# Edge-weighted graph layer: selections behind the aggregate's addition, attribute chain one turn sooner, GpSimd gathers all of the last half

## The chip, the cores and the metric

The kernel runs on one core of a Trainium2 chip. The metric is device time in microseconds of one execution; lower is better. Lines such as L436 are lines of the kernel file before the change.

## The reference, cut to what matters

3125 nodes with 96 features, 103125 edges sorted by destination, 17 attributes per edge, all float32.

```python
h = maximum(layernorm(x), 0)                      # 3125 x 96
w = relu(edge_attr @ W1.T + b1) @ W2.T + b2       # 103125 x 96, one row per edge
msg = w * h[src]                                  # rows of h gathered by edge
agg = segment_sum(msg, dst, num_segments=3125)
out = x + relu(h @ Ws.T + bs + agg @ Wn.T + bn)
```

## The kernel before

Edges are cut into 806 tiles of 128. Four tiles are a block (202 blocks, numbered 0 to 201), four blocks a half (halves 0 to 50, 16 tiles each; the last half has only six tiles, 800 to 805, in blocks 200 and 201), two halves a unit, two units a pair. Every engine runs the same sequence of turns, one turn per block, written out by hand, with semaphores between the engines. The turns 0 to 3 of a half are called q = 0 to 3.

How the rows `h[src]` reach a tile has three ways. Of the 16 tiles of a half, GpSimd gathers 13 with one indirect DMA each (`gather`, L436). TensorE builds the other three ("pegs") by multiplying `h_part` with 0/1 selection matrices `pick`, which VectorE makes (`picks`, L860), and VectorE evacuates them (`evacuate`, L886). In every fourth half one of GpSimd's tiles is instead fetched by 128 single-row DMAs into `row_sb`, 80 from SyncE's queue and 48 from ScalarE's (`row_gathers`, L278), spread over a pair's turns, and then copied into place by one DMA of SyncE (`deliver`, L343 to L348). This happens in 12 groups: 11 tiles of earlier halves, and in the last pair the very last tile, 805. GpSimd gathers 647 tiles in all. Every gather of a half needs the half's index tile (`idx`, SyncE, L335) and the buffer that the half two before it used, which is free after that half's last message.

The attribute chain of a half splits `edge_attr` into three bfloat16 parts in `stack`: `attr_hi` (ScalarE, L504, in turn q = 2 of the half two before), `attr_r` (VectorE, L833, in the middle of turn q = 3), `attr_mid` (ScalarE, L509, turn q = 3), `attr_lo` (VectorE, L839, early in the next turn q = 0). Then SyncE transposes `stack` into `stackT` by DMA (`transpose`, L357), from which TensorE computes layer 1 (L636).

A block then runs: layer 1 (TensorE L636), `relu` (ScalarE L516), layer 2 (TensorE L647), `message` (VectorE L878, multiplies by the gathered rows), `scatter` (TensorE L659, with one-hot matrices of VectorE, L893), `aggregate` (VectorE L906, adds a 32-column window to `aggT`). TensorE's turn s holds layer 1 of block s+1, layer 2 of s-1 and the scatter of s-2, with peg products between them. VectorE's turn s holds message s-1, `one_hot`, the first group of selections (three or four), `window` (a register load), the second group (three), and the addition for block s-2.

Once per unit 125 output nodes are finished: `chunk` copies 125 columns of `aggT`, TensorE's `final` (L626, L628) multiplies, `finish` (VectorE L958) adds `x`, and the rows are stored. The last of these 25 runs after block 201: copy L1012, `final`, `finish`, and a store of 125 rows from SyncE (L403).

## Time and profile before

| | |
|---|---|
| runs | 866.24 us median of 3 (864.61 to 868.24) |
| profiled execution | 866.4 us, of which the span of the instructions is 864.6 us |
| mean granted TensorE clock | 0.978 of 2.4 GHz |
| busy | TensorE 792.9 us (92%), VectorE 574.7 (66%), GpSimd 639.2 (74%), ScalarE 225.6 (26%) |

The span counts from the first to the last instruction. Busy time leaves out register, branch and semaphore instructions and the issuing of DMAs by SyncE and ScalarE, so an engine whose work is a row of DMAs with an issue gap after each can be fully occupied at a busy share well under 100%.

### The profile page before, as it was taken

To read this page: it belongs to the slowest core of one execution; us is meant where nothing else is said; L and a number is where in the kernel's file an instruction comes from. 1 tells how busy PE (TensorE), PEld (TensorE's weight loads), DVE (VectorE), ACT (ScalarE), POOL (GpSimd) and SP (SyncE) were. 2 spreads that over 40 slices of the span, in tenths; PEclk is the share of its full clock that TensorE was granted. 3 is DMA by queue.
4 is the path that set the end of the run, shared out by engine and by line. 5 is a ranking of instruction groups with operands and counts; after the bars stand their busy time and mean duration, and the time that the engine had idled before them with its cause. 6 is when DMAs were issued, how large, how long until landed. Compare 5 with 4: busy or idle time off the path is not lost.

```text
span 864.6 us, 28051 instructions
## 1 busy us (share of the span) xinstructions
PE 792.9 (92%) x7240; PEld 711.2 (82%) x7240; DVE 574.7 (66%) x2285; ACT 225.6 (26%) x355; POOL 639.2 (74%) x663
## 2 busy tenths in 40 slices
PE   0479999999899999899999999899999899999995
PEld 0469888889798889798889888798888798898885
DVE  7667667576567776567776666576766576676763
ACT  2722122222122222122222222122222122222221
POOL 4777777777777777777777777777777777777772
PEclk9989999999999999999999999999999899999997
DMA  7633443453453453453453463354353344354351
GB/s 196 125 76 81 101 103 85 98 107 84 84 116 87 92 109 85 82 115 89 91 111 85 82 119 86 82 107 97 80 118 86 82 98 102 87 105 99 83 110 32
DMA packets 161585, 83.41 MB, mean 96 GB/s; under 512 B 137111, under 2 KB 150282, under 8 KB 161512
## 3 DMA queue, kind: packets, MB, share of 16 engines
q1 hardware_dynamic: 136536, 49.55, 26.9%
q0 software_dynamic: 20704, 31.84, 17.3%
q10 hardware_dynamic: 4272, 1.38, 0.7%
q14 instruction: 68, 0.56, 0.2%
q8 instruction: 5, 0.08, 0.0%
HBM read 52.97 MB, written 2.40 MB: 64 GB/s over the span
## 4 chain that ended last, share of the span: by engine, by line
POOL 43%; issue 21%; PE 17%; SPq 8%; DMA 7%; DVE 2%; DVEq 0%; POOLq 0%; ACT 0%
POOL gathered L436 43%; PE ps_g L676 10%; SPq L278 5%; PE ps_l L647 4%; DMA gathered<-h_rows,idx 3%; DMA stackT<-stack 3%; PE ps_ag L659 2%; SPq L271 1%; PE ps_l L636 1%; SPq L357 1%; DMA x_sb<-x_in 1%; DVE msg L878 0%; DMA h_rows<-h_sb 0%; SPq L335 0%; DVE pick L860 0%
## 5 line engine op out<-in xcount | busy, mean ns | idle before, releaser
L436 POOL DMA_INDIRECT gathered<-h_rows,idx x647 | 630.4, 974 | 202.6 <-issue 195.0
L676 PE MATMUL ps_g<-h_part,pick 125*128 125x288 bf16 x3675 | 689.0, 288 | 13.4 <-DVE gathered L886 12.4
L676 PEld LDWEIGHTS ps_g<-h_part,pick 125*128 125x128 bf16 x3675 | 362.4, 117 | 42.2 <-DVE gathered L886 28.0
L647 PE MATMUL ps_l<-w_sb,relu 97*128 97x96 f32 x1616 | 292.5, 264 | 0.0
L647 PEld LDWEIGHTS ps_l<-w_sb,relu 97*128 97x128 f32 x1616 | 268.0, 194 | 21.8
L860 DVE TENSOR_SCALAR pick<-srcx 125x384 bf16<-125x384 f16 x1250 | 265.9, 278 | 7.0 <-issue 5.9
L659 PEld LDWEIGHTS ps_ag<-hot,msg 128*96 128x96 f32 x1616 | 231.5, 165 | 25.7 <-DVE msg L878 5.1
L516 ACT ACTIVATE relu<-ps_l 96x512 f32<-96x512 f32 x202 | 120.3, 595 | 487.3 <-PE ps_l L636 393.5
L878 DVE TENSOR_TENSOR msg<-ps_l,gathered 128x384 f32<-128x384 f32 x202 | 112.2, 555 | 193.1 <-PE ps_l L647 184.4
L659 PE MATMUL ps_ag<-hot,msg 128*96 128x32 f32 x1616 | 224.9, 222 | 5.0 <-DVE msg L878 5.0
L636 PE MATMUL ps_l<-stackT,w_s 122*96 122x512 bf16 x202 | 79.0, 391 | 26.1 <-DMA stackT<-stack 25.7
L886 DVE TENSOR_REDUCE gathered<-ps_g 128x96 f32<-128x288 f32 x147 | 65.7, 447 | 20.4 <-issue 20.4
L509 ACT CAST stack<-nat_r 128x816 bf16<-128x816 f32 x52 | 45.8, 881 | 122.4 <-DVE nat_r L833 122.4
L893 DVE TENSOR_TENSOR hot<-local,iota_f 128x128 f32<-128x128 f32 x202 | 57.5, 284 | 0.0
L636 PEld LDWEIGHTS ps_l<-stackT,w_s 122*96 122x96 bf16 x202 | 25.0, 124 | 34.2 <-issue 28.6
L504 ACT CAST stack<-nat 128x816 bf16<-128x816 f32 x52 | 45.2, 869 | 0.0
L958 DVE SCALAR_TENSOR_TENSOR fin_sb<-ps_l,x_sb 125x96 f32<-125x96 f32 x25 | 6.4, 257 | 51.8 <-PE ps_l L647 44.2
L906 DVE TENSOR_TENSOR aggT<-aggT,ps_ag 96x32 f32 x202 | 34.9, 173 | 1.7 <-PE ps_ag L659 1.4
L839 DVE TENSOR_TENSOR stack<-nat_r,stack 128x272 bf16<-128x272 f32 x51 | 22.7, 446 | 2.1 <-ACT stack L509 0.4
L833 DVE TENSOR_TENSOR nat_r<-nat,stack 128x272 f32<-128x272 f32 x52 | 22.5, 432 | 1.3 <-ACT stack L504 1.3
L847 DVE TENSOR_SCALAR srcx<-srcb,first 125x384 f16<-125x384 int32 x50 | 23.1, 462 | 0.0
L609 PE MATMUL ps_l<-dstf,ones 1*128 1x204 f32 x2 | 1.0, 604 | 17.1 <-DVE dstf L811 17.1
(71 smaller groups left out, 116.8 us busy)
## 6 DMA issues: line engine op xcount, KB each, us to landing
row_sb<-h_rows SPq DMA_DIRECT2D x960, 0.4 KB
gathered<-h_rows,idx POOLq DMA_INDIRECT x647
srcb<-src_rows SPq DMA_DIRECT2D x51, 187.5 KB
row_sb<-h_rows ACTq DMA_DIRECT2D x576, 0.4 KB
nat<-attr_half SPq DMA_DIRECT2D x53, 136.0 KB
out_rows<-fin_sb ACTq DMA_DIRECT2D x24, 46.9 KB
x_sb<-x_in SPq DMA_DIRECT2D x1, 1050.0 KB
idx<-src_half SPq DMA_DIRECT2D x52, 8.0 KB
```

The source lines that it names most:

```text
L436: pool.indirect_dma_start(g_sb[k][:, j, :], None, h_dram[:, :], bass.IndirectOffsetOnAxis(ap=idx_sb[k][:, j:j + 1], axis=0)).then_inc(gath ...
L504: a.copy(stack[k][:, :, 0:3 * ED].rearrange("p t (n f) -> p t n f", n=3), nat[k][:, :, :].unsqueeze(2).broadcast_to([P, HTILES, 3, ED])).t ...
L509: a.copy(stack[k][:, :, 3 * ED:6 * ED].rearrange("p t (n f) -> p t n f", n=3), nat_r[:, :, :].unsqueeze(2).broadcast_to([P, HTILES, 3, ED] ...
L516: a.activation(r_sb[s % RBUFS][0:D, :], ps_l1[s % 2][0:D, :], ACT.Relu).then_inc(relu_done, 1)
L636: mm(ps_l1[s % 2][0:D, :], w1_s[:, :], stackT[k][0:KS, q * BLOCK:(q + 1) * BLOCK, :].rearrange("k t e -> k (t e)"), start=True, stop=True) ...
L647: last = mm(ps_l2[s % 2][:, j * D:(j + 1) * D], r_sb[s % RBUFS][:, j * TILE:(j + 1) * TILE], w2_sb[:, :], start=True, stop=True)
L659: last = mm(ps_ag[s % 2][0:D, 0:WIN], msg[s % 2][:, j, :], hot[s % 2][:, j, :], start=(j == 0), stop=(j == BLOCK - 1))
L676: last = mm(ps[:, 0:NPARTS * D], pick[k][:, c, at * TILE:(at + 1) * TILE], h_part[:, c].rearrange("p n f -> p (n f)"), start=(c == 0), sto ...
L860: last = v.tensor_scalar(pick[k][:, c, cols], srcx[k][:, cols], float(c), None, ALU.is_equal)
L878: v.tensor_tensor(msg[s % 2][:, :, :], ps_l2[s % 2][:, 0:BLOCK * D].rearrange("p (j f) -> p j f", j=BLOCK), g_sb[k][:, q * BLOCK:(q + 1) * ...
L886: v.tensor_reduce(g_sb[k][:, HTILES - PEG[k] + j, :], ps_g[peg_bank(k, j)][:, 0:NPARTS * D].rearrange("p (n f) -> p f n", n=NPARTS), AX.X, ...
L893: v.tensor_tensor(hot[s % 2][:, :, :], local[:, bass.ds(b * BLOCK, BLOCK)].unsqueeze(2).broadcast_to([P, BLOCK, WIN]), iota_f[:, 0:WIN].un ...
```

## The change

1. VectorE's turn: the second group of selections goes behind the aggregate's addition (and the register load ahead of it).
2. Attribute chain one turn sooner: `attr_hi` in q = 1, `attr_r` at the very end of q = 2, `attr_mid` in q = 2, `attr_lo` at the very end of q = 3.
3. The row group of the last pair is dropped: GpSimd gathers six instead of five tiles in the last half (648 in all), SyncE and ScalarE fetch no single rows in the last pair (which is written out of their loops for that), `deliver` and the message's wait for it at the end go.
4. The last `final` waits for the last addition and reads `aggT` in place; the copy L1012 and its waits go.
5. The last store is split in two: 112 rows from SyncE's queue, 13 from ScalarE's.

```diff
-ROW_TILES = [(2 * u + 1) * HTILES + ROW_J for u in range(3, UNITS, PAIR)] + [TILES - 1]
+ROW_TILES = [(2 * u + 1) * HTILES + ROW_J for u in range(3, UNITS, PAIR)]
+ROW_GROUPS = len(ROW_TILES)
@@ SyncE, pair(v)
+                rows = not (known(v) and v == ROW_GROUPS)
+                slots = ROW_SLOTS if rows else [None] * len(ROW_SLOTS)
+                if rows:
+                    sp.dma_start(row_idx[:, :], row_src[:, bass.ds(TILE * v, TILE)]).then_inc(row_idx_in, 16)
...
-            with sp.Fori(1, UNITS // PAIR) as v:
+            with sp.Fori(1, ROW_GROUPS) as v:
                 pair(v)
-            deliver(UNITS // PAIR, 0, ROW_LAST)
+            pair(ROW_GROUPS)
...
-            sp.dma_start(out[(NC - 1) * NP:NC * NP, :], fin_sb[:, :]).then_inc(row_io, 16)
+            sp.dma_start(out[(NC - 1) * NP:(NC - 1) * NP + 112, :], fin_sb[0:112, :]).then_inc(row_io, 16)
@@ GpSimd
-            gather(UNITS, 0, TILES - UNITS * UNIT * BLOCK - 1)
+            gather(UNITS, 0, TILES - UNITS * UNIT * BLOCK)
@@ ScalarE, turn
+                if q == 1 and not last:
+                    attr_hi(u + 1, k)
                 if q == 2 and not last:
-                    attr_hi(u + 1, k)
-                if q == 3 and not last:
                     attr_mid(u + 1, k)
@@ ScalarE, end
+            act.wait_ge(fin_done, NC)
+            act.dma_start(out[(NC - 1) * NP + 112:NC * NP, :], fin_sb[112:NP, :]).then_inc(row_io, 16)
@@ TensorE, final
+                if known(c) and c == NC - 1:
+                    pe.wait_ge(agg_done, BLOCKS)
+                    mm(ps_fin, aggT[:, c * NP:(c + 1) * NP], wn_sb[:, :], start=False, stop=True).then_inc(fin_ps, 1)
@@ VectorE, message
-                if known(u) and u == UNITS and s == ROW_LAST // BLOCK:
-                    dve.wait_ge(row_copied, 16 * len(ROW_TILES))
@@ VectorE, turn
-                if q == 0 and more:
-                    attr_lo(nu, nk)
-                if q == 3 and more:
-                    attr_r(u + 1, k)
+                if known(u) and u == 0 and s == 0:
+                    attr_lo(0, 1)
                 if before:
                     one_hot(pu, ps)
                 if more:
                     picks(nu, nk, q, 0)
                 if adds:
                     at = window(qu, qs)
-                if more:
-                    picks(nu, nk, q, 1)
                 if s == CHUNK_S + 1 and not (known(u) and u == 0):
                     dve.wait_ge(chunk_done, u)
                 if adds:
                     aggregate(qu, qs, at)
+                if more:
+                    picks(nu, nk, q, 1)
                 if s == CHUNK_S and not (known(u) and u == 0):
                     chunk(u - 1)
+                if q == 2 and more:
+                    attr_r(u + 1, k)
+                if q == 3 and more:
+                    attr_lo(u + 1, k)
@@ VectorE, end
-            dve.wait_ge(agg_done, BLOCKS)
-            dve.wait_ge(fin_ps, NC - 1)
-            v.tensor_copy(agg_chunk[:, :], aggT[:, (NC - 1) * NP:NC * NP]).then_inc(chunk_done, 1)
```

## Rows read from the trace of the kernel before

**Rows 1.** Costliest groups: busy, mean ns of one, idle before and its releaser

```profile
L436 POOL DMA_INDIRECT gathered<-h_rows,idx x647 | 630.4, 974 | 202.6 <-issue 195.0
...
L833 DVE TENSOR_TENSOR nat_r<-nat,stack 128x272 f32<-128x272 f32 x52 | 22.5, 432 | 1.3 <-ACT stack L504 1.3
```

**Rows 2.** Timeline of GpSimd: first and last gather (start us, us, what, idle before)

```profile
21.30 1.18 POOL L436 DMA_INDIRECT gathered<-h_rows,idx  x1 [5.38 <-DMA h_rows<-h_sb]
...
847.95 0.94 POOL L436 DMA_INDIRECT gathered<-h_rows,idx  x1 [0.30 <-issue]
```

**Rows 3.** Timeline: last message of half 41, first gather of half 43

```profile
725.90 0.56 DVE L878 TENSOR_TENSOR msg<-ps_l,gathered 128x384 f32<-128x384 f32 x1 [0.19 <-DVE gathered L886]
...
729.76 1.13 POOL L436 DMA_INDIRECT gathered<-h_rows,idx  x1 [0.30 <-issue]
```

**Rows 4.** Waits from 90 us on: total us, times, longest

```profile
PE ps_l L636 <- DMA stackT<-stack: 13.8, 8, 2.7
```

**Rows 5.** Timeline: TensorE's wait once a unit, SyncE's rows ahead of a transpose, a stall

```profile
648.52 0.30 PE L676 MATMUL ps_g<-h_part,pick 125*128 125x288 bf16 x1 [0.40 <-DVE gathered L886]
...
670.90 6.48 SPq L278 DMA_DIRECT2D row_sb<-h_rows  x16
...
680.11 0.30 PE L676 MATMUL ps_g<-h_part,pick 125*128 125x288 bf16 x1 [0.43 <-DVE gathered L886]
...
683.88 0.65 PE L636 MATMUL ps_l<-stackT,w_s 122*96 122x512 bf16 x1 [2.62 <-DMA stackT<-stack]
...
717.26 0.30 PE L676 MATMUL ps_g<-h_part,pick 125*128 125x288 bf16 x1 [0.40 <-DVE gathered L886]
```

**Rows 6.** Timeline: VectorE's addition in q = 2, ScalarE in q = 3, TensorE's q = 0

```profile
437.89 0.17 DVE L906 TENSOR_TENSOR aggT<-aggT,ps_ag 96x32 f32 x1
...
441.16 0.88 ACT L509 CAST stack<-nat_r 128x816 bf16<-128x816 f32 x1 [2.36 <-DVE nat_r L833]
...
443.73 0.59 ACT L516 ACTIVATE relu<-ps_l 96x512 f32<-96x512 f32 x1 [1.69 <-PE ps_l L647]
...
445.28 0.38 PE L636 MATMUL ps_l<-stackT,w_s 122*96 122x512 bf16 x1
```

**Rows 7.** Timeline of SyncE's queue at the end

```profile
851.01 3.15 SPq L278 DMA_DIRECT2D row_sb<-h_rows  x8
...
861.24 0.34 SPq L403 DMA_DIRECT2D out_rows<-fin_sb  x1
```

**Rows 8.** Timeline of VectorE at the end

```profile
857.24 0.56 DVE L878 TENSOR_TENSOR msg<-ps_l,gathered 128x384 f32<-128x384 f32 x1 [5.37 <-DMA gathered<-row_sb]
...
859.68 0.18 DVE L906 TENSOR_TENSOR aggT<-aggT,ps_ag 96x32 f32 x1 [1.39 <-PE ps_ag L659]
859.90 0.22 DVE L1012 COPY agg_chunk<-aggT 96x125 f32<-96x125 f32 x1
```

**Rows 9.** Timeline of TensorE at the end

```profile
851.33 1.11 PE L647 MATMUL ps_l<-w_sb,relu 97*128 97x96 f32 x8
852.27 0.79 PE L659 MATMUL ps_ag<-hot,msg 128*96 128x32 f32 x8
858.09 1.46 PE L659 MATMUL ps_ag<-hot,msg 128*96 128x32 f32 x8 [5.03 <-DVE msg L878]
...
860.18 0.73 PE L628 MATMUL ps_l<-wn_sb,agg_chunk 96*125 96x96 f32 x2
```

**Rows 10.** Chain that ended last: gathers, from the instruction's start to landing

```profile
77.95 3.18 DMA gathered<-h_rows,idx
338.40 5.08 DMA gathered<-h_rows,idx
```

**Rows 11.** Windows at the end: length, busy (x) of PE, PEld, DVE, ACT, POOL, clock, DMA share, GB/s

```profile
849.00:853.00 4.00, 4.00 (x43) 3.95 (x41) 2.48 (x9) 0.78 (x2) 0.00 (x0) 1.00 0.09 18
...
858.00:862.00 4.00, 2.72 (x12) 2.27 (x12) 0.85 (x4) 0.00 (x0) 0.00 (x0) 0.50 0.02 4
```

**Rows 12.** DMA in 40 slices of 0.1 us, from 861 to 865 us

```profile
GB/s 0 0 164 0 0 0 0 0 0 0 46 65 73 73 77 132 0 0 15 12 8 8 8 8 19 19 0 0 0 0 0 0 0 0 0 0 0 0 0 0
```

More of the change, by code:

```diff
@@ L51 @@
 ROW_J = HTILES - PMAX - 1
-ROW_LAST = TILES - 1 - UNITS * UNIT * BLOCK
-ROW_TILES = [(2 * u + 1) * HTILES + ROW_J for u in range(3, UNITS, PAIR)] + [TILES - 1]
-assert UNITS % PAIR == 1 and max(b for _, b in ROW_TURNS.values()) == TILE and HTILES - PMAX - ROW_J == 1
+ROW_TILES = [(2 * u + 1) * HTILES + ROW_J for u in range(3, UNITS, PAIR)]
+ROW_GROUPS = len(ROW_TILES)
+assert UNITS % PAIR == 1 and ROW_GROUPS == UNITS // PAIR - 1 and max(b for _, b in ROW_TURNS.values()) == TILE and HTILES - PMAX - ROW_J == 1
 def peg_before(u, k):
@@ L244, in landed @@
             if known(u) and u == UNITS:
-                each_last = max(0, min(BLOCK, TILES - 1 - (UNITS * UNIT + s) * BLOCK))
+                each_last = max(0, min(BLOCK, TILES - (UNITS * UNIT + s) * BLOCK))
                 return 16 * (first + each * (UNITS - 1) + each_last)
@@ L254, in last_slot @@
             v, a = at
-            if a == 0 and not known(v):
+            if a == 0 and not (known(v) and v == 0):
                 eng.wait_ge(row_copied, 16 * v)
@@ L382, in pair @@
                 transpose(u, 1)
-                if not known(v):
+                if not (known(v) and v == 0):
                     deliver(v, 1, ROW_J)
-                sp.dma_start(row_idx[:, :], row_src[:, bass.ds(TILE * v, TILE)]).then_inc(row_idx_in, 16)
-                load_half(u + 1, 0, (v, 0), (None, ROW_SLOTS[0]), first=v)
+                rows = not (known(v) and v == ROW_GROUPS)
+                slots = ROW_SLOTS if rows else [None] * len(ROW_SLOTS)
+                if rows:
+                    sp.dma_start(row_idx[:, :], row_src[:, bass.ds(TILE * v, TILE)]).then_inc(row_idx_in, 16)
+                load_half(u + 1, 0, (v, 0), (None, slots[0]), first=v if rows else None)
                 transpose(u + 1, 0)
-                load_half(u + 1, 1, (v, 0), ROW_SLOTS[1:3])
+                load_half(u + 1, 1, (v, 0), slots[1:3])
                 transpose(u + 1, 1)
-                load_half(u + 2, 0, (v, 1), ROW_SLOTS[3:5])
+                load_half(u + 2, 0, (v, 1), slots[3:5])
                 transpose(u + 2, 0)
-                load_half(u + 2, 1, (v, 1), ROW_SLOTS[5:7])
+                load_half(u + 2, 1, (v, 1), slots[5:7])
             pair(0)
-            with sp.Fori(1, UNITS // PAIR) as v:
+            with sp.Fori(1, ROW_GROUPS) as v:
                 pair(v)
-            deliver(UNITS // PAIR, 0, ROW_LAST)
+            pair(ROW_GROUPS)
             sp.wait_ge(nat_in[0], 16 * (UNITS + 2))
@@ L418, in _ @@
                     sp.dma_start(out[bass.ds(c * NP, NP), :], fin_sb[:, :]).then_inc(row_io, 16)
-                sp.wait_ge(row_io, 32 + 32 * NC)
+                sp.wait_ge(row_io, 48 + 32 * NC)
         @block.gpsimd
@@ L577, in pair @@
                 for i in range(PAIR * UNIT):
-                    if i == min(ROW_TURNS):
+                    rows = not (known(v) and v == ROW_GROUPS)
+                    if rows and i == min(ROW_TURNS):
                         rows_free(act, v)
-                    turn(u + i // UNIT, i % UNIT, part=ROW_TURNS.get(i))
+                    turn(u + i // UNIT, i % UNIT, part=ROW_TURNS.get(i) if rows else None)
             pair(0)
-            with act.Fori(1, UNITS // PAIR) as v:
+            with act.Fori(1, ROW_GROUPS) as v:
                 pair(v)
+            pair(ROW_GROUPS)
             for s in range(REST):
@@ L626, in final @@
                 mm(ps_fin, own_chunk[:, :], ws_sb[:, :], start=True, stop=False)
-                pe.wait_ge(chunk_done, c + 1)
-                mm(ps_fin, agg_chunk[:, :], wn_sb[:, :], start=False, stop=True).then_inc(fin_ps, 1)
+                if known(c) and c == NC - 1:
+                    pe.wait_ge(agg_done, BLOCKS)
+                    mm(ps_fin, aggT[:, c * NP:(c + 1) * NP], wn_sb[:, :], start=False, stop=True).then_inc(fin_ps, 1)
+                else:
+                    pe.wait_ge(chunk_done, c + 1)
+                    mm(ps_fin, agg_chunk[:, :], wn_sb[:, :], start=False, stop=True).then_inc(fin_ps, 1)
             def layer1(u, s):
@@ L1054, in _ @@
                     dve.wait_ge(m_fin, c + 1)
-                    dve.wait_ge(row_io, 32 + 16 * NC + 16 * c)
+                    dve.wait_ge(row_io, 48 + 16 * NC + 16 * c)
                     v.scalar_tensor_tensor(fin_sb[:, :], ps_fin, 0.0,
```

2 lines of the change are left out of this document (1 added, 1 removed).

## The prediction

> **What bounds the kernel now.** I read the costliest groups first, then GpSimd's timeline, the waits, and last the timelines of the final 15 us. By busy time TensorE, at 92%, looks like the bound. In the costliest groups the reader is to see that GpSimd's gathers have almost no idle time of their own: 630.4 us busy and 195.0 us of "issue", which is the 0.30 us gap behind each [rows 1]. Together 825.4 us, and from the first to the end of the last gather there are 848.89 - 21.30 = 827.6 us [rows 2]. So GpSimd runs as one unbroken row of 647 gathers, 1.28 us each, and its end is fixed by their number, whatever the others do, as long as it is never made to wait.
>
> How near it is to waiting: a half's gathers need the last message of the half two before. At the tightest place the message ended at 725.90 + 0.56 = 726.46 and the gather began at 729.76, 3.3 us later [rows 3]; read in the same way, every other half has more. TensorE runs behind GpSimd by that lag. Its own pace, by its regular wait once a unit, is 680.11 - 648.52 = 31.6 us a unit [rows 5], while GpSimd needs 25.5 gathers x 1.275 = 32.5 us [rows 1]. TensorE is the faster by 0.9 us a unit, and gives that back in layer-1 stalls for `stackT`: 8 of them, 13.8 us [rows 4]. The unit with one took 717.26 - 680.11 = 37.15 us, 5.6 more than the clean one, for a stall of 2.62 [rows 5]; the rest is work at the lower clock after it (the matmul behind it shows 0.65 us where others of its form take 0.38 [rows 5, 6]).
>
> The end is something else. The last gather ends at 848.89, but the last message starts only at 857.24, after 5.37 us of waiting for tile 805 from the single rows [rows 8]: SyncE still issues eight of them from 851.01 on [rows 7], and then the copying DMA, on which the message waits [rows 8]. TensorE had done layer 2 of block 201 by 852.44 [rows 9].
>
> **The change part by part.** The sum is made against the profiled execution: span 864.6, time 866.4, so 1.8 us lie around the span. Its time is 0.16 us above the median shown.
>
> Tile 805 by GpSimd. One more gather: the last starts at 847.95 + 1.25 = 849.20. How long it takes to land is bounded from both sides by gathers of the chain, 3.18 and 5.08 us from the instruction's start [rows 10]. At the end the DMA engines are nearly free (share 0.09 [rows 11]), so I take 3.5, near the low bound: 852.7. TensorE is ready at 852.44 if it is no later than before, so the last message starts at 852.7 instead of 857.24: **-4.5 us**. With 3.18 it is -4.9, with 5.08 -3.0. The 80 row DMAs of SyncE and 48 of ScalarE that go from the last pair were hidden except for this tail; without them transposes and relus there can only come sooner, and GpSimd, which does not wait for them, gains nothing.
>
> TensorE behind the last message. The eight scatter products took 1.46 us, the same eight just before 0.79 [rows 9], because the granted clock had fallen from 1.00 (2.4 GHz) to 0.50 (1.2 GHz) after 5 us of idling [rows 11]. Now TensorE is idle for under 1 us between 853.06 and the message's end at 853.3, so I take the higher level: **-0.65**, and **-0.35** for the last product pair (0.73 to about half [rows 9]). If the clock falls all the same, both are nothing.
>
> The copy L1012. The addition ends at 859.86, the copy runs 859.90 to 860.12, TensorE starts at 860.18 [rows 8, 9]. Without the copy it starts some 0.06 us after the addition: **-0.26**.
>
> The split store. The store is issued at 861.24 and its bytes move from 862.0 to 863.6; after the first 0.6 us of that (46 to 132 GB/s) there follow ten slices at 19 GB/s or less [rows 12]. That is a transfer with most of its rows queued on few engines. If 112 rows spread over 16 engines, the thin part goes, **-0.8 us**; at worst nothing. The rows show how unevenly it ran, not why. The Trainium skill (DMA: Bandwidth & Descriptors, Why a DMA increments its semaphore by 16) says a copy uses the largest number of engines up to 16 that divides its rows, so 5 for 125 and 16 for 112. The same page (Rules for kernel authors) speaks against the edit: two transfers to disjoint partition parts serialize and are not worth it. By the first the sum keeps its 0.8, by the second it loses it.
>
> VectorE's order. Per turn nothing is added or removed. The second group of selections is wanted by TensorE only in the next half, so its cover is more than a turn. The addition may now reach the queue before its scatter is done and hold the three selections behind it; VectorE is 66% busy, so of a turn of 31.6 / 8 = 3.95 us it has 1.3 to spare, and the fullest turn, q = 0, loses `attr_lo`, an operation like `attr_r` (0.43 us [rows 1]). Cost 0; without that idle time up to 0.3 us a turn, and then of VectorE, not of GpSimd.
>
> Attribute chain. Same instructions, those of `attr_r` 0.43 us each [rows 1]. `attr_mid` on ScalarE must wait for `attr_r`, which now ends VectorE's turn q = 2: the addition ended at 438.06, so about 438.5 [rows 6]. Behind it on ScalarE stand four row DMAs, in q = 2 of a unit's first half a node copy, and then the next relu, which before ran ahead of it. In q = 3, where `attr_mid` stood, the next relu began 443.73 - 441.16 = 2.57 us after it [rows 6]; so now 438.5 + 2.57 = 441.1, and done by 442. Its layer 2 follows the layer 1 of 445.28 [rows 6]: 3 us to spare, cost 0. The transposes become ready some 2.5 us sooner, but in every fourth half, where TensorE stalls, SyncE has 16 single rows, 6.48 us, ahead of the transpose, as before the stall shown [rows 5]; those and not `stack` make it late, and they stay. So the eight stalls stay, and since GpSimd is the bound, they would give nothing if they went.
>
> Sum: -4.5 - 0.65 - 0.35 - 0.26 - 0.8 = -6.6 us. Span 858.0, time 859.8; the 0.16 us to the median are left out. **Prediction 859.8 us**, 0.74% less.
>
> **The rivals.**
>
> (1) *The tail is cut, but half of it comes back*: the last gather lands after 5.08 us (+1.6), the clock falls anyway (+1.0), the split gives nothing (+0.8): 863.2 us, inside 0.5% of before (861.9 is the edge). Or TensorE itself is late at the end by one more stall with its low clock (5.6 us): 865.1. For it speaks that it takes only the far end of each bound; against it that the DMA engines are idle there.
>
> (2) *Slower: TensorE's lag reaches GpSimd.* Place: the relu that now stands behind `attr_mid`. If it comes more than 3 us later than now, TensorE waits in layer 2, falls to the low clock, and each such unit costs up to 5.6 us. GpSimd has 3.3 us of margin. It decides once TensorE has lost 3.3 (margin) + 6.6 (the gain) + 4.3 (0.5%) = 14.2 us, about three such units more than before; with six the time is some 860 + 34 - 3 = 890. Against it: 3 us to spare, and 0.9 us of TensorE's pace regained a unit.
>
> (3) *The loop gets faster too*, since fewer gathers are stretched (974 ns mean against 0.94 for the undisturbed one [rows 1, 2], 647 x 0.03 = 19 us in all). If a tenth of it goes, 858. Nothing moved touches the number of selections, so I expect neither gain nor loss beyond 2 us.
>
> (4) *The split store serializes* and gives nothing, everything else as forecast: 860.6. Rows 12 speak against it, since the thin slices leave engines free. It is the result that the skill's rule on disjoint parts would give.
>
> **How the numbers follow.** Forecast 0.50 (858.5 to 861.5, its own range), rival (4) 0.12, (3) 0.05, (1) 0.23, (2) 0.10. Half a per cent, 4.3 us, is about what a measurement can tell. Faster by more holds the forecast, (3), (4) and a little of (1): 0.70. Within: most of (1): 0.21. Slower: most of (2): 0.09. The range reaches from the low landing bound less 2 us of gather variation, 857.5, to the late TensorE of (1), 865.0.
>
> **What would show it.** GpSimd: 648 gathers, idle before still only "issue", last start near 849.2. VectorE: no wait for `row_sb`; last message near 852.7. TensorE: the last eight scatter products at 0.8 us. The DMA slices of the last store without the thin second half. Waits on L636 still seven or eight. I am wrong if GpSimd's gathers show waits for messages, if ScalarE's relu holds up L647, or if TensorE rather than the gather releases the last message.

## The result and the profile after

The changed kernel took **885.56 us** (median of 4 runs, 880.51 to 890.64), the kernel before 865.52 us (4 runs beside them). The ratio is 1.0224 with a 95% interval of 1.0187 to 1.0262: slower by 2.2% (the interval leaves no doubt of a loss, but does not settle whether it is over 2%), where 0.74% faster was forecast. The profiled execution took 883.84 us, with a span of 882.0 us against 864.6.

I read the costliest groups first, those that answer to [rows 1] (busy us, mean ns of one | idle before):

```profile
L439 POOL DMA_INDIRECT gathered<-h_rows,idx x648 | 655.0, 1011 | 202.9 <-issue 190.6 <-DMA h_rows<-h_sb 5.6 <-DVE msg L887 3.7
...
L871 DVE TENSOR_SCALAR pick<-srcx 125x384 bf16<-125x384 f16 x1250 | 262.8, 265 | 0.0
```

GpSimd is still one unbroken row, but each gather in it lasts 1011 ns on the mean instead of 974: 24.6 us more in all, of which one more gather is 0.94. The idle time before them is the same 0.30 us each. The 3.7 us that the row puts down to VectorE's message are 12 such gaps; from 90 us on no gap is longer than 0.3 us. So GpSimd hardly ever waited between gathers; its instructions themselves became longer. Its first and last gather, which answer to [rows 2]:

```profile
20.64 1.17 POOL L439 DMA_INDIRECT gathered<-h_rows,idx  x1 [5.62 <-DMA h_rows<-h_sb]
...
871.94 0.94 POOL L439 DMA_INDIRECT gathered<-h_rows,idx  x1 [0.30 <-issue]
```

From the end of the last gather to the end of the span it is 882.0 - 872.88 = 9.1 us, before it was 864.6 - 848.89 = 15.7. That is the whole account: first gather 0.7 us sooner, gathers 24.6 longer, what follows the last one 6.6 shorter, idle time 0.1 more: +17.4 us.

The end on VectorE, which answers to [rows 8]:

```profile
874.72 0.56 DVE L887 TENSOR_TENSOR msg<-ps_l,gathered 128x384 f32<-128x384 f32 x1 [1.76 <-DMA gathered<-h_rows,idx]
...
877.17 0.18 DVE L915 TENSOR_TENSOR aggT<-aggT,ps_ag 96x32 f32 x1 [1.41 <-PE ps_ag L670]
878.18 0.26 DVE L969 SCALAR_TENSOR_TENSOR fin_sb<-ps_l,x_sb 125x96 f32<-125x96 f32 x1 [0.83 <-PE ps_l L636]
```

On TensorE, which answers to [rows 9]:

```profile
875.58 1.46 PE L670 MATMUL ps_ag<-hot,msg 128*96 128x32 f32 x8 [1.97 <-DVE msg L887]
...
877.41 0.73 PE L636 MATMUL ps_l<-wn_sb,aggT 96*125 96x96 f32 x2
```

And the two halves of the last store, on SyncE's and on ScalarE's queue, where [rows 7] has one:

```profile
878.47 0.36 SPq L406 DMA_DIRECT2D out_rows<-fin_sb  x1
```

```profile
878.47 0.37 ACTq L594 DMA_DIRECT2D out_rows<-fin_sb  x1
```

The message now waits for the last gather's data, which land 2.70 us after that gather's start (the message starts 2.78 us after it), and not for a copy of single rows. TensorE's last products are no quicker than before: they are at the low clock again. Windows of the end (the columns of [rows 11]):

```profile
872.00:876.00 4.00, 2.00 (x18) 1.78 (x18) 1.79 (x6) 0.00 (x0) 0.88 (x1) 0.77 0.11 25
876.00:879.00 3.00, 2.15 (x11) 1.82 (x10) 0.44 (x2) 0.00 (x0) 0.00 (x0) 0.50 0.02 5
```

**What ends the kernel now.** Each engine closes the program with a DRAIN. These are GpSimd's and SyncE's (duration in ns, start in us):

```profile
L106 POOLq DRAIN  x1: 22959/22959/22959, 858.8 to 858.8; - x1
```

```profile
L106 SPq DRAIN  x1: 7/7/7, 881.1 to 881.1; - x1
```

SyncE's comes behind the wait for the last store and ends at 881.10. GpSimd's stands behind its gathers (its record begins while the last of them still run) and ends at 858.83 + 22.96 = 881.79, which is 8.9 us after the end of its last gather; only then do all engines meet for the end at 882.0. In the kernel before, GpSimd's DRAIN ended at 857.72, also 8.8 us after its last gather, and SyncE's at 864.38, so there the store ended the kernel. Now GpSimd does.

**What a long gather lies beside.** From 100 us on, 126 gathers of 590 are longer than 1.0 us and 40 longer than 1.25; before it was 56 and 4 of 588. Of the 126, 103 begin while VectorE runs a selection, 9 on a one-hot, 7 on `srcx` (the subtraction that makes the selections' source indices), and 7 while VectorE stands idle ahead of the addition. Of the 56 before, 28 begin on an attribute operation, 14 on a selection, 12 on a one-hot and 2 on `srcx`. Here is one of them, on GpSimd's timeline:

```profile
435.01 0.94 POOL L439 DMA_INDIRECT gathered<-h_rows,idx  x1 [0.30 <-issue]
436.26 1.71 POOL L439 DMA_INDIRECT gathered<-h_rows,idx  x1 [0.30 <-issue]
```

And VectorE's timeline beside it:

```profile
436.12 0.17 DVE L915 TENSOR_TENSOR aggT<-aggT,ps_ag 96x32 f32 x1
436.22 0.58 DVE L871 TENSOR_SCALAR pick<-srcx 125x384 bf16<-125x384 f16 x3
436.72 0.43 DVE L850 TENSOR_TENSOR stack<-nat_r,stack 128x272 bf16<-128x272 f32 x1
```

The gather begins 0.04 us into the second group of selections, and `attr_lo` (L850) follows that group without a gap. `attr_lo` ends at 436.72 + 0.43 = 437.15; the gather ends at 437.97, 0.82 us later. The same 0.82 us (within 0.03) fits 55 of the 56 long gathers of the kernel before, and 63 of the 126 here: the length is the end of what the gather is held by, less its own start, plus 0.82. An undisturbed one takes 0.94. So VectorE keeps GpSimd out, here for the three selections and `attr_lo` together, and every such hold moves the whole rest of the row.

The other 63 of the 126 are of a second kind: they end 0.80 to 0.81 us after the *start* of the addition, whether the last selection of the first group ended just then or half a microsecond before. Here GpSimd is held while VectorE does nothing:

```profile
257.81 0.76 DVE L871 TENSOR_SCALAR pick<-srcx 125x384 bf16<-125x384 f16 x3
259.00 0.18 DVE L915 TENSOR_TENSOR aggT<-aggT,ps_ag 96x32 f32 x1 [0.43 <-PE ps_ag L670]
```

```profile
258.79 1.02 POOL L439 DMA_INDIRECT gathered<-h_rows,idx  x1 [0.30 <-issue]
```

The selections end at 258.57, the gather begins at 258.79 in VectorE's idle time, and it ends at 259.81, 0.81 us after the addition's start. These 63 gathers make 11 of the 35 us by which the gathers from 100 us on exceed 0.94 us each; before, the excess was 14 us, and no gather was of this kind.

The Trainium skill (SBUF — State Buffer, SBUF: two separate sides) describes such a lock on a port pair that VectorE and GpSimd share, and warns that a DMA issued from GpSimd waits for it while VectorE runs an operation in a two-port mode; the trace agrees for the selections, on which 103 of the 126 long gathers begin. The Trainium skill, in the same section, has the lock last for one whole instruction. The trace differs there: one hold lasted over three selections and `attr_lo`, 1.71 us in all, and the second kind reaches into VectorE's idle time.

### The profile page after: what moved, and what is told of

It is laid out like the page before. It is cut to its first block, busy times and chain, and to the rows that moved or that the text cites. A ratio compares the mean times of both kernels' runs of the same rounds, so it can differ in the third digit from the quotient of the medians.

```text
span 882.0 us, 27564 instructions
## 1 busy us (share of the span) xinstructions
PE 794.0 (90%) x7240; PEld 710.3 (81%) x7240; DVE 562.9 (64%) x2285; ACT 224.3 (25%) x355; POOL 663.8 (75%) x664
## 3 DMA queue, kind: packets, MB, share of 16 engines
q10 hardware_dynamic: 4202, 1.36, 0.7%
## 4 chain that ended last, share of the span: by engine, by line
POOL 31%; issue 20%; PE 18%; SPq 16%; DMA 10%; DVE 4%; DVEq 1%; POOLq 0%; ACT 0%
POOL gathered L439 30%; PE ps_g L687 10%; SPq L278 9%; DMA gathered<-h_rows,idx 6%; PE ps_l L658 4%; SPq L271 2%; SPq L357 2%; PE ps_ag L670 2%; DMA stackT<-stack 2%; DMA idx<-src_half 1%; PE ps_l L647 1%; DVE pick L871 1%; DVE msg L887 1%; SPq L323 1%; DVE gathered L895 1%
## 5 line engine op out<-in xcount | busy, mean ns | idle before, releaser
L439 POOL DMA_INDIRECT gathered<-h_rows,idx x648 | 655.0, 1011 | 202.9 <-issue 190.6
L687 PE MATMUL ps_g<-h_part,pick 125*128 125x288 bf16 x3675 | 688.0, 288 | 33.5 <-DVE gathered L895 32.9
L871 DVE TENSOR_SCALAR pick<-srcx 125x384 bf16<-125x384 f16 x1250 | 262.8, 265 | 0.0
L647 PE MATMUL ps_l<-stackT,w_s 122*96 122x512 bf16 x202 | 79.0, 391 | 24.6 <-DMA stackT<-stack 23.9
L850 DVE TENSOR_TENSOR stack<-nat_r,stack 128x272 bf16<-128x272 f32 x52 | 22.4, 432 | 0.7 <-ACT stack L512 0.7
L858 DVE TENSOR_SCALAR srcx<-srcb,first 125x384 f16<-125x384 int32 x50 | 20.6, 413 | 0.0
```

Of the source, the lines that this page charges most:

```text
L439: pool.indirect_dma_start(g_sb[k][:, j, :], None, h_dram[:, :], bass.IndirectOffsetOnAxis(ap=idx_sb[k][:, j:j + 1], axis=0)).then_inc(gath ...
L647: mm(ps_l1[s % 2][0:D, :], w1_s[:, :], stackT[k][0:KS, q * BLOCK:(q + 1) * BLOCK, :].rearrange("k t e -> k (t e)"), start=True, stop=True) ...
L687: last = mm(ps[:, 0:NPARTS * D], pick[k][:, c, at * TILE:(at + 1) * TILE], h_part[:, c].rearrange("p n f -> p (n f)"), start=(c == 0), sto ...
L871: last = v.tensor_scalar(pick[k][:, c, cols], srcx[k][:, cols], float(c), None, ALU.is_equal)
```

## The experiments

**The first four: which part of the change.** Theory A: the attribute operations, now right behind the selections at the end of the turn, make the holds longer. The expectations below set three rivals against it: rival B, the single rows gone from the last pair; rival C, the second group of selections behind the addition, enough by itself; rival D, the attribute chain's earlier DMA traffic.

`e1_tail_only` keeps only the end of the change (tile 805 by GpSimd, no copy, split store):

```
 turn: ... attr_lo / attr_r, one_hot, picks 0, window, picks 1, aggregate     (as before)
-gather(UNITS, 0, TILES - UNITS * UNIT * BLOCK - 1)
+gather(UNITS, 0, TILES - UNITS * UNIT * BLOCK)
```

> The kernel before with edits 3 to 5 alone (last half all by GpSimd, last product from aggT in place, store split); selections and attribute chain as before. Theory A (the loss comes from GpSimd's gathers being stretched when an attribute operation stands right behind selections on VectorE): gathers as before, 0.97 to 0.98 us mean, and the end shortened by 5 to 6.5 us, so 859 to 861.5 us. Rival B (the loss comes from taking the single rows out of the last pair, or from the written-out pair): 875 or more.

Measured: 861.38 us, ratio 0.9941 (0.9922 to 0.996), gathers 974 ns. The end of the change makes the kernel faster, by about 5 us, and rival B falls.

`e2_addition_first` is the kernel before with the one move on VectorE:

```
-                if more:
-                    picks(nu, nk, q, 1)
                 if adds:
                     aggregate(qu, qs, at)
+                if more:
+                    picks(nu, nk, q, 1)
```

> The kernel before with edit 1 alone: second group of selections behind the addition, attribute chain as before. Theory A: no attribute operation stands behind the selections, so gathers keep 0.97 to 0.98 us mean and the time is 864 to 868 us. Rival C (the addition's wait on VectorE, or selections in two groups of three, stretch the gathers or hold TensorE): gathers near 1.0 us mean, time 875 or more.

Measured: 890.38 us, ratio 1.0274 (1.0236 to 1.0312). Its gathers against those of e1 in the costliest groups, e1 first:

```profile
L439 POOL DMA_INDIRECT gathered<-h_rows,idx x648 | 631.1, 974 | 203.2 <-issue 192.8 <-DMA h_rows<-h_sb 5.9 <-DVE msg L887 3.0
```

```profile
L436 POOL DMA_INDIRECT gathered<-h_rows,idx x647 | 657.0, 1015 | 202.3 <-issue 193.0 <-DMA h_rows<-h_sb 5.3 <-DMA idx<-src_half 2.7
```

One move of three short instructions past one addition makes the gathers 26.6 us longer than the 630.4 us of [rows 1], and that is the loss. It is rival C's result, not theory A's.

`e3_chain_last` has only the attribute chain moved, one turn sooner and last in VectorE's turn (ScalarE's `attr_hi` and `attr_mid` move from q = 2 and 3 to q = 1 and 2, as in the change):

```
-                if q == 0 and more: attr_lo(nu, nk)
-                if q == 3 and more: attr_r(u + 1, k)
                 ... (all selections, addition, chunk)
+                if q == 2 and more: attr_r(u + 1, k)
+                if q == 3 and more: attr_lo(u + 1, k)
```

> The kernel before with edit 2 alone: chain one turn sooner and last in the turn, but all selections ahead of the addition, so that the addition stands between selections and attribute operation. Theory A in its narrow form (it takes selections directly ahead of the attribute operation): 864 to 869 us, gathers at 0.98. Theory A in its wide form (any burst of selections shortly ahead does it): 875 to 890, gathers at 1.0 or more. Rival D (the earlier chain moves the transposes and loads into the gathers' DMA traffic): 875 to 890 too; the next kernel tells these two apart.

Measured: 861.37 us, ratio 0.9947 (0.9924 to 0.997), gathers 970 ns. It makes the kernel faster, by 4.6 us, which no theory of its expectation had foreseen, and rival D falls with it: the earlier chain by itself makes no gather longer.

`e4_chain_sooner_mid_turn` is the changed kernel with the attribute operations moved away from the second group, ahead of the one-hot:

```
+                if q == 2 and more: attr_r(u + 1, k)
+                if q == 3 and more: attr_lo(u + 1, k)
                 if before: one_hot(pu, ps)
                 ...
-                if q == 2 and more: attr_r(u + 1, k)
-                if q == 3 and more: attr_lo(u + 1, k)
```

> The changed kernel, but both attribute operations of VectorE in the middle of the turn (behind the evacuation, ahead of the one-hot), still one turn sooner. Theory A: nothing but the last-in-turn place made the gathers long, so 0.97 to 0.98 us mean and 858 to 862 us. Rival D (the chain's earlier time and its DMA traffic): stays at 880 or more, with gathers at 1.0 or more.

Measured: 881.93 us, ratio 1.0192 (1.015 to 1.0234), gathers 1003 ns. The number is the one that rival D named, but e3 has ruled that out. Theory A falls: without the neighbour the holds are a little shorter, and nearly all of the loss stays.

**The changed kernel without the one move, and the dose.** `f1_all_but_addition_first` is the changed kernel with `picks(nu, nk, q, 1)` put back ahead of the addition, `f5_best_store_whole` the same with the last store in one piece.

> The changed kernel with edit 1 alone undone: all selections ahead of the addition, every other edit kept. The runs so far put the whole loss on edit 1 and about 5 us of gain each on edit 2 and on edits 3 to 5. Theory E (only the second group behind the addition stretches the gathers; the other gains add): gathers 0.97 us mean, 855 to 859 us. Rival F (the gains of the chain and of the end are the same few us, both are single rows coming earlier at the end): 859 to 862 us. Rival (chain last in the turn directly behind other work also hurts): over 866 us.

> The kernel of the run before this one, with the last store in one piece of 125 rows from SyncE. If the split gained the 0.8 us forecast, this is 0.5 to 1 us slower; if two queues' issue and landing cost what the spread gives, the same within 0.5 us, or up to 1 us faster. In the trace: from the store's issue to the end 3.3 to 3.4 us for the whole store, against the split's.

Measured: f1 859.32 us, ratio 0.9891 (0.9858 to 0.9924); f5 **856.33 us**, ratio 0.9882 (0.9832 to 0.9931). Both beat both kernels, and their intervals overlap. f1 and the changed kernel differ in the one move alone, so that is what lies between 859 and 886.

The next three ask how many selections stand behind the addition, and whether cutting the row in two is enough. `f3_one_late` is e2 with `PICKS_LATE = 1`, `f7_all_behind` is e2 with `picks 0` and `picks 1` both behind the addition, `f2_split_by_one_hot` keeps the addition last and puts the one-hot between the groups:

```
 f2: picks 0, one_hot, picks 1, window, aggregate
 f3: one_hot, picks 0 (all but one), window, aggregate, picks 1 (one)
 f7: one_hot, window, aggregate, picks 0, picks 1
```

> Edit 1 alone, but with only the last selection of each turn behind the addition instead of three. Both forms of theory E: a gather can be held by one selection only, 0.1 us or less beyond its free time, so most of the 24 us go: gathers 0.97 to 0.985 us mean, 864 to 873 us. Rival C (the addition's place itself, not the selections behind it, costs the time): still 885 or more.

> Edit 1 carried to the end: all six or seven selections of a turn behind the addition. If a gather is held to the end of the group that follows the addition, whatever its length, holds grow to up to 1 us: gathers 1.05 us mean or more, over 895 us. If only the last three selections ahead of a wait hold it (Theory H with a short queue), the share of gathers that fall there is as with three behind: 880 to 893 us. If it is the cut into two groups, it is gone: 862 to 869 us.

> The kernel before, selections still all ahead of the addition, but cut into two groups by the one-hot operation (which never waits here): first group, one-hot, second group, register load, addition. Theory E1 (cutting the row of selections into groups of three is what holds gathers to a group's end): gathers 1.0 us mean or more, 880 or more. Theory E2 (it takes a second group queued behind an instruction that waits): gathers 0.97 us, 862 to 869 us.

Measured: f3 870.13 us, ratio 1.0028 (0.9998 to 1.0058), gathers 985 ns; f7 962.72 us, ratio 1.1087 (1.0934 to 1.124), gathers 1128 ns; f2 865.73 us, ratio 0.9984 (0.9956 to 1.0011), gathers 974 ns. With 0, 1, 3 and all selections behind the addition the kernel takes 866, 870, 890 and 963 us; the step to one is at the edge of the noise in time (the interval begins at 0.9998) and shows in the gathers (985 against 974 ns). Being cut in two costs nothing. A row of seven selections in f7, on VectorE, and the gather that begins in it, on GpSimd:

```profile
410.61 0.18 DVE L906 TENSOR_TENSOR aggT<-aggT,ps_ag 96x32 f32 x1
410.72 1.26 DVE L860 TENSOR_SCALAR pick<-srcx 125x384 bf16<-125x384 f16 x7
```

```profile
411.13 1.66 POOL L436 DMA_INDIRECT gathered<-h_rows,idx  x1 [0.30 <-issue]
```

410.72 + 1.26 + 0.82 = 412.80, and the gather ends at 412.79: it was held for the whole rest of the row. Not all are: of the 146 gathers that selections held in f7, 66 were held to the row's end, and 80 were let in at the end of an earlier selection.

**Where the one-hot stands, and a nop.** `f6_nop_between` is e2 with a `nop` of VectorE ahead of each selection of the second group. `g1_one_hot_last` moves e2's one-hot behind the second group, `g2_one_hot_behind_addition` moves it between the addition and the second group:

```
 f6: one_hot, picks 0, window, aggregate, (nop, selection) x3
 g1: picks 0, window, aggregate, picks 1, one_hot
 g2: picks 0, window, aggregate, one_hot, picks 1
```

> Edit 1 alone, with an empty instruction ahead of each of the three selections behind the addition. Theory G (the second group is issued without a break, so a gather finds no gap until its end): the holds go down to one selection, gathers under 0.985 us mean, 863 to 872 us. Theory H (what counts is what follows the group: VectorE parks on the wait of the next message and lets the gather in only when all it has is done): unchanged, gathers 1.0 us or more, 883 to 893 us.

> Edit 1 alone, but the one-hot operation (which never waits) moved from ahead of the selections to the very end of the turn, behind the second group. Theory H in its simple form (it takes a waiting instruction directly behind the selections): holds gone, 862 to 870 us. Theory G (it is the three issued in one go behind the addition) or H with everything before the wait counted in: holds last to the end of the one-hot operation, gathers 1.02 us mean or more, 885 to 900 us, as the attribute operations did in the changed kernel.

> Edit 1 alone, but the one-hot operation between the addition and the second group: first group, register load, addition, one-hot, second group. Theory G in the form that it takes a group queued up while the addition before it waits: still held, 885 to 893 us. If it takes the addition (PSUM operand, register address) directly ahead of the group: gone, 862 to 870 us. Theory H (what stands behind): unchanged, 883 to 893 us.

Measured: f6 891.19 us, ratio 1.0263 (1.0185 to 1.0341), gathers 1017 ns, so the nops open no gap; g1 895.38 us, ratio 1.0311 (1.0233 to 1.039), gathers 1028 ns, the holds now reach to the end of the one-hot; g2 878.21 us, ratio 1.0114 (1.0044 to 1.0184), gathers 995 ns, a little under half of the loss and between the two results that I had expected.

**What it is about the addition.** The comparison of single gathers gave a sharper question. Take the gathers from 100 us on whose start falls on a selection, and for which the gather before had made one of the selections before wait (that selection lasts over 0.3 us and ends 0.08 us after the gather before); call this a hand-over. The table has what VectorE ran since, up to the gather's start (the expectation of i1 below has earlier counts of the same kind, of fewer gathers):

| kernel | since the hand-over | gathers | over 1.0 us | mean ns |
|---|---|---|---|---|
| before | only selections | 110 | 0 | 946 |
| f5 | only selections | 116 | 1 | 946 |
| f2 | the one-hot between | 33 | 0 | 956 |
| f3 | addition between, one selection behind it | 36 | 22 | 992 |
| e2 | only selections | 46 | 8 | 969 |
| e2 | addition between, up to three behind it | 42 | 42 | 1292 |
| g2 | addition and one-hot between | 17 | 16 | 1366 |
| changed kernel | only selections | 50 | 16 | 974 |
| changed kernel | addition between, up to three behind it | 17 | 17 | 1641 |

With all selections ahead of the addition, the next gather is let in at once, although the row of selections goes on. If the addition lies between, it is held. The 8 of e2 and the 16 of the changed kernel are holds of the second kind: they begin in the first group or on its last selection and last to the addition's start.

Two places that stand alike in time show it. In the kernel before, VectorE and then GpSimd:

```profile
409.74 1.47 DVE L860 TENSOR_SCALAR pick<-srcx 125x384 bf16<-125x384 f16 x7
411.13 0.17 DVE L906 TENSOR_TENSOR aggT<-aggT,ps_ag 96x32 f32 x1
```

```profile
409.24 1.20 POOL L436 DMA_INDIRECT gathered<-h_rows,idx  x1 [0.30 <-issue]
410.75 0.95 POOL L436 DMA_INDIRECT gathered<-h_rows,idx  x1 [0.31 <-issue]
```

The same place in e2:

```profile
403.75 0.94 DVE L860 TENSOR_SCALAR pick<-srcx 125x384 bf16<-125x384 f16 x4
404.61 0.17 DVE L906 TENSOR_TENSOR aggT<-aggT,ps_ag 96x32 f32 x1
404.71 0.58 DVE L860 TENSOR_SCALAR pick<-srcx 125x384 bf16<-125x384 f16 x3
```

```profile
403.29 1.15 POOL L436 DMA_INDIRECT gathered<-h_rows,idx  x1 [0.32 <-issue]
404.75 1.36 POOL L436 DMA_INDIRECT gathered<-h_rows,idx  x1 [0.30 <-issue]
```

In both, a gather (1.20 and 1.15 us) makes the third selection wait, and 0.30 us after that gather's end the next one begins, with 0.46 us of selections to come before (411.21 - 410.75) and 0.54 in e2 (404.71 + 0.58 - 404.75). Before, it takes 0.95 us; in e2, with the addition in between, 1.36, which is 404.71 + 0.58 + 0.82 - 404.75. These gathers account for 42 x 0.35 = 15 us of the 24 that e2 has more than before from 100 us on. Gathers that start on a selection without a hand-over ahead of them make nearly all of the rest: 92 of them at 1065 ns, where before has 79 at 988.

The second kind of hold has a pattern of its own. It is in every kernel with a group of selections ahead of the short operation on `ps_ag` and three directly behind it (37 to 71 gathers of over 1.0 us in e2, e4, f6, g1, h2, j1, j2 and the changed kernel), and in none of the others: not where all selections are ahead, not with one behind (f3), not with the one-hot between (g2), not with no group ahead (f7). In g2 20 long gathers and in f2 6 fit neither kind, and what held them is not known.

The addition brings a wait for its scatter and an operation. `h1_wait_alone_ahead` puts the wait ahead of the second group and leaves the addition behind it; `h2_wait_before_first_group` waits ahead of the first group and then runs the addition ahead of the second without a wait:

```
 h1: one_hot, picks 0, window, wait(scat_done), picks 1, aggregate
 h2: one_hot, wait(scat_done), picks 0, window, aggregate, picks 1
```

> Against the kernel before, one thing is added: VectorE waits for the scatter, which the addition needs, ahead of the second group of selections; the addition itself stays behind that group. With the addition ahead of the group the kernel took 890.4 us and its gathers 1015 ns. If it is the wait directly ahead of the selections that makes them hold the gathers (the row is then issued from a standing start), this one shows gathers of 1005 to 1020 ns and 882 to 892 us. If it is the addition's operation directly ahead of them (it reads PSUM and an address in a register), gathers stay at 974 to 985 ns and the time at 865 to 870.

> The addition stands ahead of the second group of selections as in the changed kernel, but VectorE waits for its scatter already ahead of the first group, so that the addition starts without a wait. If the wait directly ahead of the second group is the cause, the second group is harmless now and the first one, which stands directly behind the wait, does the harm instead or nothing does: gathers that begin in the second group are at about 960 ns. If the addition's operation is the cause, gathers that begin in the second group still last 1100 ns and more on the mean, the whole mean is near 1010 and the time 882 to 892 us.

Measured: h1 864.7 us, ratio 0.999 (0.9959 to 1.0021), gathers 980 ns; h2 885.8 us, ratio 1.0213 (1.0157 to 1.0268), gathers 1006 ns. So it is not the wait: without the operation between the groups it does nothing, and with the operation between them most of the loss stays although the wait has moved away.

The last three change the operation. `i1_reduction_between` is the kernel before with VectorE's reductions of `ps_g` between the groups, the addition last; in `j1_constant_address` e2's additions all go to the first 32 columns of `aggT`; in `j2_copy_for_addition` they are copies from PSUM:

```
 i1: one_hot, picks 0, window, evacuate (q = 1 to 3), picks 1, aggregate
-                win = aggT[:, bass.ds(at, WIN)]
+                win = aggT[:, 0:WIN]                                        (j1)
-                v.tensor_tensor(win, win, ps_ag[s % 2][0:D, 0:WIN], ALU.add)
+                v.tensor_copy(win, ps_ag[s % 2][0:D, 0:WIN])                (j2)
```

> The kernel before, with one move: in the turns q = 1 to 3 VectorE's reduction of ps_g stands between the two groups of selections; the addition stays behind both. In the kernel before, a gather that begins during the selections after one of them was made to wait by the gather before it is never held up when only selections were run since (81 of 81, mean 946 ns); with the one-hot between neither (45 of 45); with the addition between it is (in the kernel with the addition first 28 of 28 that have one more selection to come, mean 1283). If it is an operation that reads PSUM between the groups that does it, the reduction does the same: the gathers behind such a hand-over last over 1150 ns, the whole mean is 990 to 1015 and the time 875 to 890 us. If it is something of the addition alone (its address from a register, its 0.17 us), the gathers stay at 970 to 980 ns and the time at 864 to 869.

> The kernel with the addition ahead of the second group (890.4 us, gathers 1015 ns), but every addition goes to the first 32 columns of aggT instead of the window whose address VectorE read into a register; the register is still loaded. It leaves out the placing of the sums. If the register address is what makes the group behind the addition hold the gathers, they come back to 970 to 985 ns and 864 to 872 us. If it is anything else of the addition, they stay at 1005 to 1020 ns and 885 to 893 us.

> The same kernel (890.4 us, 1015 ns) with the addition replaced by a copy of the same 96 x 32 from PSUM to the window; it leaves out the adding up of windows that overlap, so VectorE no longer reads SBUF in this operation, only writes it. If reading aggT and ps_ag together is the cause, gathers come back to 970 to 985 ns and 864 to 872 us. If a short operation that writes SBUF between the groups is enough, or its register address, they stay at 1005 to 1020 ns and 885 to 893 us.

Measured: j1 886.64 us, ratio 1.0241 (1.0171 to 1.0311), gathers 1011 ns; j2 888.19 us, ratio 1.0259 (1.0211 to 1.0307), gathers 1018 ns. j1 leaves out the placing of the sums and j2 the adding up; VectorE's order is that of e2 in both. Neither the address from a register nor the SBUF operand is by itself the cause. i1 took 887.24 us, ratio 1.0261 (1.0164 to 1.0358), which looks like a hit for the theory that any operation on PSUM does it, and is none:

```profile
L436 POOL DMA_INDIRECT gathered<-h_rows,idx x647 | 629.1, 972 | 218.7 <-issue 193.2 <-DVE msg L878 18.0 <-DMA h_rows<-h_sb 5.4
```

Its gathers are short (972 ns). A gather behind a hand-over begins here while the reduction is still running, or on the selection ahead of it, and so before the second group: 30 gathers from 100 us on, none held. So i1 does not show what a gather would do that begins behind a reduction as the 42 of e2 do behind the addition, and it neither bears out nor rules out the theory of PSUM. It is slow for another reason: the reduction is later, TensorE waits for its bank of `ps_g` (50.2 us in all from 90 us on, where f2 shows 10.5), and its lag reaches GpSimd, which waits 18.0 us for messages. That is rival (2) of the prediction, brought about by another change. In waits, from 90 us on:

```profile
PE ps_g L676 <- DVE gathered L886: 50.2, 47, 1.3
POOL gathered L436 <- DVE msg L878: 18.0, 8, 2.9
```

i1 does show one thing about the second kind. Seven of its gathers begin 0.06 us after the last selection and 0.20 to 0.29 us ahead of the addition, in VectorE's idle time, and take 0.94 us. Eight that begin alike, 0.22 to 0.28 us ahead of the addition, in e2 and in the changed kernel are all held to the addition's start. In i1 no selections stand behind the addition; its other difference is the reduction ahead of the group, so the cause is not shown by this alone.

What stays open is which property of this short operation on `ps_ag` makes VectorE keep the row behind it closed to GpSimd, where the one-hot (0.28 us, SBUF only) does not. Two are left: its length of 0.17 us, which was not tried, and that it reads PSUM, which i1 does not settle. For the second kind it is open too whether it takes this operation, or any with three selections directly behind it.

## Why the prediction was wrong, step by step

**What bounds the kernel** was right. In every kernel but i1 GpSimd's gathers run as one row with 0.30 us gaps (h2 has one gap of 1.1 us), and the time follows from their mean length and the piece behind the last one.

**The step that failed** is "VectorE's order. Per turn nothing is added or removed ... Cost 0", together with rival (3), where I wrote that gathers are stretched by selections, that "nothing moved touches the number of selections", and took 2 us as the bound of it. I had the quantity that decides in hand, 19 us of stretching in [rows 1] and [rows 2], and tied it to the number of selections. It hangs on their order: the same 1250 selections gave 974 ns a gather in the one order and 1015 in the other, by holds to the end of the row behind the addition and by holds to the addition's start. Where the sum has 0, e2 measures +26.6 us of gather time, and the changed kernel +23.7 (655.0 - 630.4, less one gather of 0.94). I costed the move on the moved engine, where it is free in fact: VectorE's selections became shorter (265 ns from 278), because GpSimd did the waiting instead. The selections' mean of before should have warned me: it is 278 ns where their median is 251, because 171 of those from 100 us on last over 0.3 us, so two engines were already taking turns.

**What ends the kernel** is a second step that the prediction had wrong. Its sum ends at the store, 858.0 - 849.20 = 8.8 us after the start of the last gather. GpSimd's own end is not in it: 0.94 us of gather, 8.9 to its DRAIN's end and 0.2 more come to 10.1 us, and the changed kernel, e1, f1 and f5 all have 10.06 or 10.07. Before, it was hidden, since the store's path ended 6.7 us later. In these four SyncE's DRAIN, behind the store, ends 0.6 to 1.4 us ahead of GpSimd's, so whatever the parts below gained on the store's path in that range could not reach the time. In e1 the store's path by itself came out as forecast: SyncE's DRAIN ended 15.49 us after the end of the last gather before and 7.56 in e1, less 1.25 for the gather added, -6.7 us. What GpSimd does in these 8.9 us no row shows.

**Tile 805 by GpSimd** was right in kind. From the start of the last gather to the end of the span it was 16.65 us before and 10.06 after; less 1.25 for the gather added, -5.3 us, where the sum had -6.6 with all its parts. The gather's data landed in time for the message to start 2.7 to 2.9 us after its start in the changed kernel, e1, f1 and f5, below my low bound of 3.18.

**TensorE's clock**: forecast -0.65 and -0.35, measured 0 in the changed kernel. It idled 1.97 us, not under 1, ahead of the eight products, and they took 1.46 us at the low clock. In e1 the idle time was 0.93 us, and there both terms came:

```profile
852.38 0.84 PE L670 MATMUL ps_ag<-hot,msg 128*96 128x32 f32 x8 [0.93 <-DVE msg L887]
...
853.63 0.42 PE L636 MATMUL ps_l<-wn_sb,aggT 96*125 96x96 f32 x2
```

I had let the last message follow TensorE's layer 2 at once; in the changed kernel it came 2.0 us behind it. The two levels and their prices were right (the window from 852 to 855 of e1 has a granted clock of 0.99, the one from 876 to 879 of the changed kernel 0.50). Even in e1 they did not reach the time, by the paragraph on what ends the kernel: 10.07 us, as in the changed kernel.

**The copy** went as forecast: the last product pair starts at 877.41, with no copy between it and the addition.

**The split store**: forecast -0.8. In the time it gained nothing, and could not, since GpSimd's end came later: with the store split (f1) and whole (f5) the piece from the last gather's start to the end is the same 10.06 to 10.07 us. The bytes did move faster: in 0.9 us, where they took 1.6 in [rows 12] and in f5, so the thin second half went as forecast. But from the issue to SyncE's DRAIN the split store took 2.63 us in the changed kernel and 2.72 to 2.95 in e1, e4 and f1, and the whole one 3.14 before and in f5, but 2.74 in e3. So a gain of 0.8 us does not show there either; a smaller one is not excluded. Rival (4) had the result, but nothing here shows its reason.

**The attribute chain**: forecast 0, e3 measures -4.6 us (0.9947) by itself, and f1 is 2.1 us below e1. In e3 `stackT` stalls of TensorE remain (10, 8.5 us against 8 and 13.8 in [rows 4]), as forecast worth nothing; GpSimd's gathers are 2.6 us shorter, its row began 1.0 us sooner, and what follows the last gather's start is 0.9 us shorter (15.7 against 16.6). The second of these is chance in part: the first gather starts anywhere from 20.2 to 21.4 us over all the kernels here. Why the gathers are shorter is not shown.

**Rival (2)**, TensorE's lag, did not occur here: GpSimd waited for no message beyond the 0.30 us gap. TensorE did wait more, 33.5 us for `ps_g` in the profile after; that was TensorE's own slack, since a longer row of gathers gives it more.

## What to carry to other kernels

When GpSimd issues DMAs back to back and sets the end, VectorE's program is part of its cost: an instruction moved for nothing on VectorE can lengthen the gathers beside it. Before such a move is costed at nothing, compare the mean of the gathers with the undisturbed one (here 974 and 944 ns), look at what VectorE runs beside the long ones, and ask what the order does to them, not the count. Before the tail is priced, look which engine ends last and which would be next: here GpSimd's own end came 6.7 us ahead of the store's, and became the limit once the store came that much sooner. And do the parts of a change one by one: here two parts gain 4 to 5 us each, and a third costs 25.

## What the runs showed that I had not expected

- A gather held by VectorE ends 0.82 us after the end of what holds it, where an undisturbed one takes 0.94. It can be held for one selection, for the rest of a row of seven (1.66 us), or for a row and an operation with two SBUF inputs behind it (1.71 us).
- With selections on both sides of the addition there is a second kind of hold, which ends 0.80 to 0.81 us after the addition's start and lasts through VectorE's idle time ahead of it (63 of the 126 long gathers of the changed kernel, none before).
- The hand-over: after GpSimd has made a selection wait, the following selections let the next gather in at once where all of them are ahead of the addition (110 of 110 before, 115 of 116 in f5). With the addition between, it is held (42 of 42 in e2). Why the addition does that, and a one-hot does not (0 of 33 in f2), is open.
- GpSimd's closing DRAIN ends 8.8 to 8.9 us after its last gather in all of these kernels.
- A `nop` of VectorE between two selections opens no gap for GpSimd (1017 against 1015 ns).
